# Reordered projection of a first attention layer: keys, queries, values last, stored two batches at a time

### What does this kernel compute?

```python
q = split_heads(query @ Wq.T + bq)      # query = layernorm(x); 16 heads of 16 features
k = split_heads(key @ Wk.T + bk)        # key = value = ctx_1024
v = split_heads(value @ Wv.T + bv)
scores = jnp.einsum('bhqd,bhkd->bhqk', q, k) / jnp.sqrt(DH) + relative_bias
scores = jnp.where(key_padding_mask[:, None, None, :], scores, -jnp.inf)
attn = jax.nn.softmax(scores, axis=-1)
out = jnp.einsum('bhqk,bhkd->bhqd', attn, v)     # then @ Wo.T + bo
...
x = x + jnp.tanh(g_xattn[0]) * L0_xattn(layernorm(x), ctx_1024, ctx_1024, ...)
x = x + jnp.tanh(g_ffn[0]) * L0_ffn(layernorm(x), ...)     # experts chosen per batch
x = x + jnp.tanh(g_xattn[1]) * L1_xattn(layernorm(x), ctx_1024, ctx_1024, ...)
x = x + jnp.tanh(g_ffn[1]) * L1_ffn(layernorm(x), ...)     # mixture of experts
```

### What was edited?

The keys are projected half of the heads by half (first the early heads of all batches), then the turns and queries in the same order, and all eight value tiles come last. A group `g` is two tiles, the same half of the heads in two batches, and is stored with one transfer for each part. `parts` has 7 homes of two tiles for the 8 groups; the last group reuses that of the first. The groups of the late heads' keys are stored after the first heads' queries, and the biases are issued by SyncE behind the first query load. Statistics, root and reciprocal are done in two halves, and the tanh of the gates moves to the end. The attention phase waits for early and late groups separately. Blank lines are left out of the diff, and of it only the core is shown.

```diff
     eng.dma_start(w.qk[:, 1, :, :], a[L + "Wk"].rearrange("(c p) n -> p c n", p=P)).then_inc(ld.k, 16)
-    if layer == 0:
-        eng.dma_start(sb.rawg[:, 0:2], a["g_xattn"].partition_broadcast(P)).then_inc(ld.gates, 16)
-        eng.dma_start(sb.rawg[:, 2:4], a["g_ffn"].partition_broadcast(P)).then_inc(ld.gates, 16)
-        for b in range(B):
-            eng.dma_start(sb.x[:, QT * b:QT * (b + 1), :], a["x"][b].rearrange("(p t) d -> p t d", p=P)
-                          ).then_inc(ld.x[b], 16)
-            if b == 0:
-                load_context(eng, w, a, ld, 2)
+    load_x(0)
+    load_context(eng, w, a, ld, 2)
+    for b in range(1, B):
+        load_x(b)
+    eng.dma_start(w.bqk[:, 0, :], a[L + "bq"]).then_inc(ld.q, 16)
+    eng.dma_start(w.qk[:, 0, :, :], a[L + "Wq"].rearrange("(c p) n -> p c n", p=P)).then_inc(ld.q, 16)
+    eng.dma_start(w.m8[:, :], a["keymask"]).then_inc(ld.mask, 16)
     eng.dma_start(w.v[:, :, :], a[L + "Wv"].rearrange("(c p) n -> p c n", p=P)).then_inc(ld.v, 16)
     eng.dma_start(w.bv[:, :], a[L + "bv"].partition_broadcast(P)).then_inc(ld.v, 16)
-    if layer == 0:
-        eng.dma_start(w.m8[:, :], a["keymask"]).then_inc(ld.mask, 16)
-    eng.dma_start(w.bqk[:, 0, :], a[L + "bq"]).then_inc(ld.q, 16)
-    eng.dma_start(w.qk[:, 0, :, :], a[L + "Wq"].rearrange("(c p) n -> p c n", p=P)).then_inc(ld.q, 16)
+    eng.dma_start(sb.rawg[:, 0:2], a["g_xattn"].partition_broadcast(P)).then_inc(ld.gates, 16)
+    eng.dma_start(sb.rawg[:, 2:4], a["g_ffn"].partition_broadcast(P)).then_inc(ld.gates, 16)
     eng.dma_start(w.bo[:, :], a[L + "bo"].partition_broadcast(P)).then_inc(ld.o, 16)
     eng.dma_start(w.o[:, :, :], a[L + "Wo"].rearrange("(c p) n -> p c n", p=P)).then_inc(ld.o, 16)
-    if layer == 0:
...
-    v_done, v_copied = sem(tag + "v_done"), sem(tag + "v_copied")
     NT = 2 * NK
     NV = TT // 2
+    KEY_EARLY, KEY_LATE, QUERY_EARLY, QUERY_LATE = (0, 1), (2, 3), (4, 5), (6, 7)
+    FIRST, LAST = KEY_EARLY[0], QUERY_LATE[-1]
+    home = {g: i for i, g in enumerate(KEY_EARLY[1:] + QUERY_EARLY + KEY_LATE + QUERY_LATE)}
+    home[FIRST] = home[LAST]
+    stored = [sem(tag + f"stored{g}") for g in range(NT // 2)]
+    at.loaded_ahead, at.joint_load = 2, True
+    at.stored_early = [(stored[g], 32) for g in KEY_EARLY + QUERY_EARLY]
+    at.stored_late = [(stored[g], 32) for g in KEY_LATE + QUERY_LATE]
     def place(n):
-        if n < NK:
-            return 1, n % DC, n // DC
-        return 0, n % NK // B, n % B
-    def part_rows(n, part):
-        which, mo, b = place(n)
-        return dram.qk[which, mo * H // 2:(mo + 1) * H // 2, part, :, b * S:(b + 1) * S].bitcast(F32)
+        return 1 if n < NK else 0, n % NK // B, n % B
+    def part(n, i):
+        return sb.parts[:, home[n // 2], i, n % 2, :]
+    def store(eng, g, i):
+        which, mo, b = place(2 * g)
+        rows = dram.qk[which, mo * H // 2:(mo + 1) * H // 2, i, :, b * S:(b + 2) * S]
+        eng.dma_start(rows.bitcast(F32), sb.parts[:, home[g], i, :, :].rearrange("p b t -> p (b t)").bitcast(F32)
+                      ).then_inc(stored[g], 16)
     with nc.Block() as block:
         @block.sync
         def _(sp):
-            if layer == 0:
-                load_rest(sp, sb, w, at, a, layer, ld)
-                sp.wait_ge(mask_kept, 1)
-                sp.dma_start(dram.keymask.bitcast(F32), w.mf[:, :].bitcast(F32)).then_inc(mask_stored, 16)
-            for n in range(NT):
-                if n == NK:
-                    sp.wait_ge(mask_stored, 16)
-                    load_keymask(sp, at, dram, 0, 2)
-                    for b in range(2):
-                        sp.wait_ge(stored[DC * b], 32)
-                    load_operand(sp, at, dram, True, 1, 0, 0, 2)
-                if n == NK + B:
-                    sp.wait_ge(consts, 3)
-                    for b in range(2):
-                        sp.wait_ge(stored[(NK + b) % PARTS], 32 * ((NK + b) // PARTS + 1))
-                    load_operand(sp, at, dram, True, 0, 0, 0, 2)
-                sp.wait_ge(low_done, n + 1)
-                sp.dma_start(part_rows(n, 1), sb.parts[:, n % PARTS, 1, :].bitcast(F32)).then_inc(stored[n % PARTS], 16)
+            load_rest(sp, sb, w, a, ld)
+            def store_low(g):
+                sp.wait_ge(low_done, 2 * g + 2)
+                store(sp, g, 1)
+            store_low(0)
+            store_low(1)
+            sp.wait_ge(mask_kept, 1)
+            sp.dma_start(dram.keymask.bitcast(F32), w.mf[:, :].bitcast(F32)).then_inc(mask_stored, 16)
+            sp.wait_ge(mask_stored, 16)
+            load_keymask(sp, at, dram, 0, 2)
+            sp.wait_ge(stored[0], 32)
+            load_operand(sp, at, dram, True, 1, 0, 0, 2)
+            sp.wait_ge(consts, 3)
+            store_low(4)
+            sp.wait_ge(stored[4], 32)
+            load_operand(sp, at, dram, True, 0, 0, 0, 2)
+            for j in range(2):
+                load_bias(sp, at, a["bias"], 0, j)
+            store_low(5)
+            for j in range(2, HG):
+                load_bias(sp, at, a["bias"], 0, j)
+            for g in KEY_LATE + QUERY_LATE:
+                store_low(g)
             sp.wait_ge(ld.o, 32)
...
@@ -221,8 +232,9 @@
                 if v == 0:
                     pe.wait_ge(ld.v, 32)
-                if v >= NV // 2:
-                    pe.wait_ge(xT_kept, 3 + (v - NV // 2) // 2)
+                    pe.wait_ge(xT_kept, B)
+                if v >= 4:
+                    pe.wait_ge(v_copied, v - 3)
                 for i in range(2):
                     t = 2 * v + i
                     for c in range(DC):
...
-                project_v(v)
             pe.wait_ge(consts, 2)
             turn(0)
             turn(1)
@@ -275,29 +283,37 @@
             turn(3)
             for n in range(NK + 2, NT):
                 project(n)
-            for v in range(NV // 2, NV):
+            for v in range(NV):
                 project_v(v)
...
+            def store_head(g):
+                act.wait_ge(head_done, 2 * g + 2)
+                store(act, g, 0)
...
             act.wait_ge(ld.bk, 16)
             for n in range(4):
                 head(n)
-            act.wait_ge(ld.gates, 32)
-            nc.scalar.activation(sb.gates[:, :], sb.rawg[:, :], ACT.Tanh).then_inc(gates_ready, 1)
-            nc.scalar.activation(sb.warm[:, 0:1], sb.ident[:, 0:1], ACT.Sqrt)
-            act.wait_ge(var_ready, 1)
-            nc.scalar.activation(sb.std[:, :], sb.rstd[:, :], ACT.Sqrt).then_inc(std_ready, 1)
-            for n in range(4, NK):
+                if n % 2:
+                    store_head(n // 2)
+            root(0)
+            head(4)
+            root(1)
+            for n in range(5, NK):
                 head(n)
-            for j in range(2, HG):
-                load_bias(act, at, a["bias"], 0, j)
             keep_x(0)
             keep_x(1)
             head(NK)
             head(NK + 1)
+            store_head(4)
             keep_x(2)
             keep_x(3)
-            for n in range(NK + 2, NT):
-                head(n)
+            head(NK + 2)
+            head(NK + 3)
+            store_head(5)
+            for g in KEY_LATE:
+                store_head(g)
+            for g in QUERY_LATE:
+                head(2 * g)
+                head(2 * g + 1)
+                store_head(g)
+            act.wait_ge(ld.gates, 32)
+            nc.scalar.activation(sb.gates[:, :], sb.rawg[:, :], ACT.Tanh).then_inc(gates_ready, 1)
...
+                if n == 2 * LAST:
+                    dve.wait_ge(stored[FIRST], 32)
...
             def normalise(b):
+                dve.wait_ge(rstd_ready, b // 2 + 1)
...
-                statistics(b)
-            for n in range(B - late, 4):
-                cut_parts(n)
-            for t in range(TT):
-                dve.wait_ge(stats_done, t + 1)
-                nc.vector.bn_aggr(sb.mv[:, t, :], sb.stats[:, t, :]).then_inc(mv_done, 1)
-            dve.wait_ge(mv_done, TT)
-            nc.vector.tensor_scalar(sb.rstd[:, :], sb.mv[:, :, 1], EPS, None, ALU.add).then_inc(var_ready, 1)
-            if layer == 0:
-                dve.wait_ge(ld.mask, 16)
-                nc.vector.tensor_scalar(w.mf[:, :], w.m8[:, :].bitcast(U8), 1.0, -NEG, ALU.subtract, ALU.mult).then_inc(mask_kept, 1)
-                dve.wait_ge(gates_ready, 1)
-                nc.vector.tensor_scalar(sb.gate03[:, :], sb.gates[:, 2:3], 0.3, None, ALU.mult)
+            cut_parts(0)
+            statistics(0)
+            cut_parts(1)
+            statistics(1)
+            variance(0)
+            cut_parts(2)
+            cut_parts(3)
+            statistics(2)
+            invert(0)
+            cut_parts(4)
+            normalise(0)
+            statistics(3)
+            variance(1)
+            cut_parts(5)
+            normalise(1)
+            cut_parts(6)
+            cut_parts(7)
             dve.wait_ge(ld.q, 32)
             nc.vector.tensor_scalar(w.bqk[:, 0, :], w.bqk[:, 0, :], SCALE, None, ALU.mult).then_inc(q_scaled, 1)
```

(164 more changed lines are left out.)

5 lines of the change are left out of this document (removed).

### What does the profiler show before the change?

The page is one execution under the profiler, slowest core; times in us unless marked ns, Lnnn a source line. Parts: engine busy times, 40 slices in busy tenths (PEclk is TensorE's granted clock), DMA queues, the critical chain, the costliest instruction groups (busy, mean ns, idle before and its releaser), DMA issues. The chain is left out here.

```text
span 951.6 us, 21027 instructions
## 1 busy us (share of the span) xinstructions
PE 896.7 (94%) x7733; PEld 555.0 (58%) x7734; DVE 563.0 (59%) x1657; ACT 505.9 (53%) x741; POOL 509.5 (54%) x554
## 2 busy tenths in 40 slices
PE   7939999999989999999999999987999899999998
PEld 3525555555558454456555555565556677777765
DVE  4526999999927434356999999937622222222226
ACT  3315999999954323336899999953111122222221
POOL 2006999999966800007999999941165022222224
PEclk9975999999989999995999999999999999999999
DMA  8763272735123334443242434132923012122116
GB/s 324 263 200 121 78 237 75 240 94 177 35 61 135 117 111 121 118 129 110 69 125 68 125 69 125 35 93 77 305 85 101 11 57 67 60 63 66 56 59 240
DMA packets 72163, 111.81 MB, mean 117 GB/s; under 512 B 17318, under 2 KB 41322, under 8 KB 69898
## 3 DMA queue, kind: packets, MB, share of 16 engines
q1 hardware_dynamic: 63066, 89.17, 30.6%
q10 hardware_dynamic: 5600, 12.06, 3.8%
q0 software_dynamic: 3408, 9.38, 2.8%
HBM read 76.99 MB, written 33.58 MB: 116 GB/s over the span
## 5 line engine op out<-in xcount | busy, mean ns | idle before, releaser
L748 POOL TENSOR_TENSOR s<-nmax,s 128x512 f32<-128x512 f32 x188 | 189.4, 1041 | 172.8 <-DVE nmax L641 171.3
L700 ACT ACTIVATE pT<-ps 128x1024 f32<-128x1024 f32 x224 | 220.9, 1036 | 31.3 <-PE ps L570 31.3
L748 POOL TENSOR_TENSOR xT<-nmax,xT 128x512 f32<-128x512 f32 x160 | 163.7, 1040 | 17.7 <-DVE nmax L641 17.6
L641 DVE CUSTOM_DVE_ANT_0 xT<-ps,bias 128x512 f32<-128x512 f32 x240 | 156.4, 688 | 23.0 <-PE ps L556 16.8
L556 PE MATMUL ps<-ks,qs 49*128 49x512 f32 (+1 forms) x512 | 142.1, 515 | 20.5 <-DMA qs<-qk_scratch 16.5
L641 DVE CUSTOM_DVE_ANT_0 s<-ps,bias 128x512 f32<-128x512 f32 x224 | 145.9, 689 | 24.1 <-PE ps L556 18.2
L588 PE MATMUL ps<-pT,vq 128*32 128x512 f32 x1024 | 137.5, 614 | 4.6 <-ACT pT L708 4.4
L556 PEld LDWEIGHTS ps<-ks,qs 49*128 49x128 f32 (+1 forms) x512 | 57.7, 199 | 131.0 <-DVE nmax L641 89.0
L1635 POOL DMA_INDIRECT slots_out<-y,id x39 | 37.7, 968 | 141.9 <-DVE y L1971 141.9
L1719 PE MATMUL ps<-gu,xgT 128*128 x312 | 98.8, 460 | 0.7 <-ACT xgT L1803 0.7
L1965 DVE TENSOR_TENSOR hs<-gs,ps 128x352 f32<-128x352 f32 x39 | 20.3, 520 | 105.5 <-ACT gs L1808 105.5
(11 more groups left out here) (205 smaller groups left out, 1218.7 us busy)
## 6 DMA issues: line engine op xcount, KB each, us to landing
qs<-qk_scratch SPq DMA_DIRECT2D x180, 64.0 KB, 2.3
bias<-in_bias SPq DMA_DIRECT2D x11, 1024.0 KB, 6.3
qk_scratch<-parts ACTq DMA_DIRECT2D x32, 256.0 KB
qk_scratch<-parts SPq DMA_DIRECT2D x32, 256.0 KB
ks<-qk_scratch SPq DMA_DIRECT2D x62, 128.0 KB, 2.9
gu<-in_gate_up SPq DMA_DIRECT2D x8, 704.0 KB, 8.7
slots_in<-zeros SPq DMA_DIRECT2D x4, 1280.0 KB, 6.3
xg<-slots_in SPq DMA_DIRECT2D x39, 130.0 KB
```

The source lines that it names most:

```text
L641: nc.vector.tensor_tensor_reduce(at.s[n % 4][:, k, :], sb.ps[:, ring_bank(tile_place[u]), :], at.bias[bias % BIAS_SLOTS][:, k, :], -1.0, 3 ...
L700: nc.scalar.activation(at.pT[:, slot(m // HG, m % HG), 2 * half:2 * half + 2, :], sb.ps[:, 2 + 2 * half:4 + 2 * half, :], ACT.Exp).then_in ...
L748: nc.gpsimd.tensor_tensor(s, at.nmax[:, n % 4, k:k + 1].to_broadcast([P, S]), s, ALU.subtract).then_inc(pool_less_max, 1)
```

### How fast was the old version?

| | before |
|---|---|
| median of 3 runs (range) | 951.69 us (951.36 to 953.97) |
| the profiled execution's own time | 953.44 us |
| its span | 951.6 us |
| TensorE busy / VectorE / ScalarE / GpSimd | 94% / 59% / 53% / 54% of the span |
| mean granted TensorE clock | 0.964 |
| DMA | 111.81 MB, mean 117 GB/s |

### What was expected?

The prediction took the kernel to wait for memory around the change, with half clock as a second term: 951.7 us less 10 for attention's earlier start and 8 for the clock is about 934 us, range 925 to 944.

### What happened to the run time?

About level: a run takes 0.23% less time than it did.

The changed kernel takes 950.64 us (median of 20 runs, 946.49 to 956.36), against 952.26 us for the kernel before on the same chip (20 runs). The ratio is 0.9977, 95% interval 0.9967 to 0.9988: faster by about a quarter of a per cent, where 934 us had been forecast.

A forecast was written before the change was run, and what follows sets the result against it.

The forecast's parts named there:

- an earlier start of attention: Between projection and attention: first queries' load returns sooner, so TensorE idles about 2 us and attention starts 10 us earlier.
- the clock term: Attention's first stretch, 72 to 96 us: with 2 us of idle, full clock instead of half, leaving 8 us of gain.
- TensorE stood idle for 16.49 us before: Kernel before, 55.9 to 72.35 us: TensorE multiplies nothing because the first query load, issued at 64.42, is outstanding.
- the first queries come at about 30 us: In the projection: first queries at about 30 us, hardly earlier than before, behind statistics, normalisation and turn.
- TensorE is free at about 60 us: End of the projection: TensorE done at 60 us, with four value tiles (7.07 us) moved behind the queries.
- the cost of the keys' new order: In the key projection: the third key tile needs context batch 2, landing near 12.7 us, costing TensorE up to 3 us.
- The first failed step: First query load, in the projection: issued at 39 us and landed at 42; it was issued at 64.42 before.
- The second failed step: Start of attention: at 62 us, after TensorE is done at 60, 10 us earlier than before.
- an earlier start reaches the end: Attention to kernel end: busy engines pace attention, so both gains, 10 us and 8 us, should reach the end.
- a stall of 1 to 2 us at the fifth head: In attention: 6 MB of stores and 4 MB of bias land near 70 us and may hold ScalarE 1 to 2 us.

### Why was the prediction wrong?

The forecast of 934 us took 10 us off for an earlier start of attention and 8 us for the clock; the kernel took 950.64. The start came 2.9 us earlier, and the clock gave nothing that shows.

The main cause, for the start: the stores of keys and queries use half of the DMA engines' time, before and after the change, and the reordering did nothing to that. With such stores alone the trace shows 203 GB/s at a share of 0.52 before and 211 GB/s at 0.50 after. With the scratch laid out so that a store is 128 even rows, on top of the change, stores alone moved 419 GB/s at a share of 1.03 (all of the time), attention began at 61.58 us, where the forecast had it, and the kernel took 943.78 us. With the loads split as that layout needs, and stores and layout left alone, it took 953.37 us, with attention at 70.84. The layout also changes where the loads read, and no run takes that apart; the rate of the stores alone is their own. The 10 us that still lie between 943.78 and the forecast of 934 are near the 8 us of the clock term, and behind the start of attention the clock was at half in that run too.

The Trainium skill, in "DMA: Bandwidth & Descriptors", section "Why a DMA increments its semaphore by 16 and not by 1", says that a transfer is spread over the largest number of engines up to 16 that divides the slowest dimension of both sides. With 8 heads on one side and 128 partitions on the other, an estimate by that rule is 8 of 16. The trace agrees with it: shares of 0.50 to 0.52 with 8 heads outermost, 1.03 with 128 rows. Which engines ran is not seen in any run here.

Point by point:

- That TensorE stood idle for 16.49 us before, and that the end of it was the query load, was read rightly, but it was half of the picture. In the kernel before SyncE issued its last four stores behind that load, from 67.11 to 70.38 us, and the projection could not close sooner. The two waits ended within 2 us of each other, so taking the first away could bring about 2 us, not 10, unless the last stores were issued much sooner as well. The forecast had no term for them. Their row in the kernel before:

```profile
67.11 3.27 SPq L193 DMA_DIRECT2D qk_scratch<-parts  x4
```

- That the first queries come at about 30 us and TensorE is free at about 60 us was right (29.91 and 60.45). So was the cost of the keys' new order: they end at 25.20 us against 22.41, though TensorE's waits for the context grew only from 6.0 to 7.2 us.
- The first failed step is the time of the first query load, "their load issued at 39 and landed at 42". It was issued at 49.80. SyncE was held 12.6 us by the key mask, which VectorE now makes behind all normalisation, and then 9.2 us by the store that the load reads, which shares some 200 GB/s with ScalarE's stores of the late keys. With the mask made earlier the load was issued at 45.10, attention began 2.1 us earlier, at 67.35, and the kernel took 947.87 us.
- The second failed step is "attention starting at 62: 10 us earlier"; it was 69.44, 2.9 us earlier. No term stood for the end of the projection, which waits for SyncE to issue everything. The last four stores stood behind the four biases (4 MB), which the kernel before had issued by 27 us, and took 10.64 us to be issued. With these four issued in the attention phase it began at 62.13 us, but stood 8.8 us at the biases and 5.0 us at the late stores, and the kernel took 948.68 us. With the biases issued from 20 us on no bias was waited for, but the query load was issued only at 60.99, and the kernel took 953.46 us. The transfers behind the issue were the limit, not the meeting point by itself.
- The clock term of 8 us was wrong in its mechanism. The half clock was laid to the idle time, and with 2 us of waiting the full clock was expected. With nine extra matmuls in that time TensorE waited 1.7 us and the clock still fell, at about 71 us, and came back at about 91. With even stores, 1.5 us of waiting, it was at half from about 62.5 to 83 us. So the long wait is not needed for the fall; whether the short one or attention's first stretch brings it, no run takes apart. (In the kernel before a wait of 1.62 us inside the projection, at 38 us, left the clock at 1.00.) In every profiled execution, ten kernels, the clock was at half behind the start of attention and came back 21 to 30 us after that start, so what it costs was never measured. The term was also too large for the stretch that it was read from, 24 us from 72 us on: VectorE was busy for 16.90 us of it, and its bias adds take 0.69 us each at half clock and at full, so by an estimate from these rows some 7 us at most could go there, and not 12.5 or 8. The gain of the change followed the start alone: 2.9 us at the start, 2.6 us in the span.
- That an earlier start reaches the end was right in the main: with even stores attention began 9.3 us earlier than with the split loads alone, and the medians are 9.6 us apart, the spans of the two profiled executions 6.4 us.
- The rate of 200 GB/s was in the prediction's own rows, and it was used only for a stall of 1 to 2 us at the fifth head. Its weight was on the store ahead of the query load and on SyncE's issuing. The DMA share at the same place, 0.52, showed engine time unused, and with the biases among the transfers 403 GB/s were moved.

### What carries over to other kernels?

When a reordering removes a wait, look for what else ended within a few microseconds of it: here the close of a phase waited for SyncE to issue its last stores, and slow stores held the issuing. Read the DMA share next to the GB/s; a steady half share with work queued is a reason to look at the transfers' shape. Here another layout was worth 9.6 us, and the reordering 1.6 us. Before pricing a clock gain, look for a trace in which the same work follows a short wait, and read whether the clock stays up there.

### What was unexpected of the hardware?

- Stores whose DRAM side is 8 heads of 16 rows move 200 to 211 GB/s at a share of 0.50 to 0.52, with rows of 2 KB as of 4 KB. With 128 even rows of 4 KB, stores alone move 419 GB/s at 1.03.
- Issuing can take long: four stores of 512 KB, right behind the issue of the same 4 MB of bias each time, took 10.64 us to issue in the changed kernel, 6.65 us with the key loads split in two, and 1.85 us with even stores. So the bytes outstanding do not settle it; what does, no run shows. One such store takes 0.63 us at 39.98 us in the changed kernel and 0.35 us as even rows.
- With nine extra matmuls behind the last values the granted clock fell to half some 2.3 us into attention, although TensorE had been busy until 1.7 us before its start, and it stayed there for about 20 us, in which the 5 us windows read 4.5 us busy and more.
- The clock can fall in a short stretch of one kernel and not of another: with the mask made earlier it was at half from about 27 to 34 us, behind a wait of 1.45 us, and the first eight query matmuls took 6.36 us instead of 3.70.
